# The FFN's inner sum on VectorE, and all of p_lo on GpSimd

### Which function is being tuned?

```python
xn = layernorm(x)
# attention: q, k, v = xn with w_q, w_k, w_v (16, 64, 128)
a = softmax(where(causal, -inf, (q @ k.T) * scale))
att = (a @ v).reshape(n, t, -1) @ w_o
# FFN: M = 64 units, INNER = 16 inner units for each
s = xn @ Win + bin_
h = relu(s[..., None] * W1 + b1)            # (8, 512, 64, 16)
g = einsum('btmh,mh->btm', h, W2) + b2      # the sum that the change moves
out = x + att + g @ Wout + bout
```

### What was edited?

VectorE no longer makes p_lo of chunk 0; GpSimd makes all five chunks. GpSimd's FFN function is gone, and so is the tile ft. VectorE runs the inner units instead, one scalar_tensor_tensor each (fg = fr * w2 + fg), at the end of the place that follows the relu's; the first unit is a tensor_scalar with the bias. ScalarE's wait for a free fr buffer counts accordingly. The FFN takes spots (1, 3), (1, 4), then three spots in slots 2 and 3 and two in slots 4 to 7; a spot in place 4 falls on place 0 of the next slot for VectorE.

```diff
-    LOW_POOL, LOW_DVE = (1, 2, 3, 4), (0,)
+    LOW_POOL, LOW_DVE = (0, 1, 2, 3, 4), ()
...
-        FFN_STEPS = 2 * INNER - 1
+        FFN_STEPS = INNER
...
 # GpSimd
-            def ffn(n, u):
...
-                pool.tensor_scalar(ft[:, :], fr[:, u % 2, :], w2s[:, u:u + 1], 1.0, ALU.mult, ALU.mult).then_inc(ffn_step, 1)
...
-                pool.tensor_tensor(fg[:, :], fg[:, :], ft[:, :], ALU.add).then_inc(ffn_step, 1)
...
 # ScalarE, hidden(n, u)
-                if positive(FFN_STEPS * n + 2 * u - 3):
-                    act.wait_ge(ffn_step, FFN_STEPS * n + 2 * u - 3)
+                if positive(FFN_STEPS * n + u - 1):
+                    act.wait_ge(ffn_step, FFN_STEPS * n + u - 1)
...
 # VectorE
+            def ffn(n, u):
+                dve.wait_ge(relu_done, INNER * n + u + 1)
+                if u == 0:
+                    V.tensor_scalar(fg[:, :], fr[:, 0, :], w2s[:, 0:1], b2s[:, 0:1], ALU.mult, ALU.add).then_inc(ffn_step, 1)
+                    return
+                dve.wait_ge(ffn_step, FFN_STEPS * n + u)
+                V.scalar_tensor_tensor(fg[:, :], fr[:, u % 2, :], w2s[:, u:u + 1], fg[:, :], ALU.mult, ALU.add).then_inc(ffn_step, 1)
...
 # VectorE, body, after the job reads of a place
+                        if c == 0 and slot == 0 and not first:
+                            for u in ffn_at(PAIRS - 1, CH - 1):
+                                ffn(n - 1, u)
+                        for u in ffn_at(slot, c - 1) if c else ffn_at(slot - 1, CH - 1):
+                            if u == 0 and not first:
+                                dve.wait_ge(job_done, at["O", -1] + 1)
+                            ffn(n, u)
 
             def epilogue():
+                for u in ffn_at(PAIRS - 1, CH - 1):
+                    ffn(NB - 1, u)
```

More of the change, by code:

```diff
@@ L213, in transformer_block @@
         fs = sb("fs", [P, HALF], f32)
-        ft = sb("ft", [P, HALF], f32)
         fr = sb("fr", [P, 2, HALF], f32)
@@ L398, in p_low @@
                 pool.tensor_tensor(p_lo[:, p % 2, s], p32[:, p % 2, s], p_hi[:, p % 2, s], ALU.subtract).then_inc(p_lo_pool, 1)
-            def ffn(n, u):
[L402 to L409, removed]
-                pool.tensor_scalar(ft[:, :], fr[:, u % 2, :], w2s[:, u:u + 1], 1.0, ALU.mult, ALU.mult).then_inc(ffn_step, 1)
-                pool.wait_ge(ffn_step, k + 1)
-                pool.sem_inc(pool_on, 1)
-                pool.tensor_tensor(fg[:, :], fg[:, :], ft[:, :], ALU.add).then_inc(ffn_step, 1)
             def prologue():
@@ L420, in body @@
             def body(n, first, last):
-                table = numbered(n, first, last)
-                at = {(kind, which): k for row in table.values() for kind, which, k, _, _ in row}
                 for slot in range(PAIRS):
@@ L428, in body @@
                             p_low(PAIRS * n + slot + 1, slot + 1, c - 1)
[L429 to L433, removed]
             batches(pool, prologue, body, lambda: None)
```

### What does the profiler show before the change?

One profiled execution on the slowest core, in us unless ns is written; L12 is line 12 of the kernel. 1 busy time (PEld: TensorE's weight loads), 2 busy tenths in 40 slices (PEclk: granted clock), 3 DMA queues, 4 the chain that ended last, 5 costly groups with the idle time before them and its releaser, 6 DMA issues.

```text
span 662.1 us, 21333 instructions
## 1 busy us (share of the span) xinstructions
PE 605.4 (91%) x7312; PEld 418.3 (63%) x7312; DVE 592.7 (90%) x1885; ACT 550.0 (83%) x1043; POOL 458.5 (69%) x521
## 2 busy tenths in 40 slices
PE   2458999999999999999999999999999999999684
PEld 1125676677757776677767776677766676667552
DVE  5887999999989999999999999899999999899832
ACT  3238998889989898889988899789988899789771
POOL 3005697758876697658876598668877598667882
PEclk9679999999999999999999999999999999999998
DMA  9442443244324343344334343434344244433200
GB/s 257 99 95 51 97 98 79 68 98 114 77 71 97 83 113 77 87 96 102 77 83 98 82 102 77 98 81 98 81 98 95 67 101 94 97 73 92 49 1 17
DMA packets 67596, 58.28 MB, mean 88 GB/s; under 512 B 8608, under 2 KB 67104, under 8 KB 67488
## 3 DMA queue, kind: packets, MB, share of 16 engines
q1 hardware_dynamic: 67488, 56.91, 35.9%
HBM read 4.32 MB, written 2.10 MB: 10 GB/s over the span
## 4 chain that ended last, share of the span: by engine, by line
PE 46%; DVE 38%; issue 7%; SPq 3%; POOL 3%; ACT 1%; DMA 0%; DVEq 0%; POOLq 0%; ACTq 0%
PE job L725 15%; PE score L725 12%; DVE approx L628 12%; PE y L725 9%; PE approx L725 5%; DVE qk L598 4%; DVE y L655 4%; DVE mx L628 3%; DVE mx L635 3%; DVE yT L601 3%; DVE p_lo L648 3%; DVE v_lo L594 3%; PE job L760 3%; POOL p_lo L398 1%; SPq L294 1%
## 5 line engine op out<-in xcount | busy, mean ns | idle before, releaser
L398 POOL TENSOR_TENSOR p_lo<-p,p_hi 128x512 f16<-128x512 f32 x256 | 309.2, 1213 | 139.3 <-ACT p_hi L483 139.3
L628 DVE CUSTOM_DVE_ANT_0 approx<-approx,maskb 128x512 f32<-128x512 f32 (+3 forms) x512 | 242.7, 506 | 24.3 <-PE approx L725 22.6
L476 ACT ACTIVATE p<-score 128x512 f32<-128x512 f32 x320 | 192.5, 602 | 56.2 <-PE score L725 50.2
L725 PE MATMUL score<-stack 128*128 128x512 f16 (+7 forms) x1024 | 222.0, 301 | 0.5 <-ACT p L476 0.4
L483 ACT ACTIVATE p_hi<-p 128x512 f16<-128x512 f32 x320 | 204.1, 638 | 1.7
L725 PE MATMUL y<-v_hi,p_hi 128*128 128x65 f16 x1280 | 149.4, 194 | 6.7 <-POOL p_lo L398 4.9
L725 PE MATMUL y<-v_lo,p_hi 128*128 128x64 f16 x1280 | 149.6, 194 | 0.0
L725 PE MATMUL y<-v_hi,p_lo 128*128 128x65 f16 x1280 | 149.5, 193 | 0.0
L725 PEld LDWEIGHTS y<-v_hi,p_hi 128*128 128x128 f16 x1280 | 120.0, 97 | 26.3 <-POOL p_lo L398 6.5
L725 PE MATMUL approx<-stack 128*128 128x512 f16 (+3 forms) x512 | 123.1, 303 | 9.5 <-DMA stack<-qk 6.0
L725 PEld LDWEIGHTS y<-v_lo,p_hi 128*128 128x128 f16 x1280 | 118.5, 98 | 8.0
(11 more groups left out here) (78 smaller groups left out, 959.4 us busy)
## 6 DMA issues: line engine op xcount, KB each, us to landing
stack<-qk SPq DMA_DIRECT2D x384, 128.0 KB, 2.4
xs<-x_dram SPq DMA_DIRECT2D x8, 256.0 KB, 5.6
out_dram<-res SPq DMA_DIRECT2D x8, 256.0 KB, 2.7
stack<-mrow SPq DMA_DIRECT2D x64, 2.0 KB
w_raw<-wqT_dram SPq DMA_DIRECT2D x1, 512.0 KB, 3.8
w_raw<-wkT_dram SPq DMA_DIRECT2D x1, 512.0 KB, 6.0
w_raw<-wvT_dram SPq DMA_DIRECT2D x1, 512.0 KB, 7.0
w_raw<-wo_dram SPq DMA_DIRECT2D x1, 512.0 KB, 8.3
```

What stands on the lines that cost most here:

```text
L398: pool.tensor_tensor(p_lo[:, p % 2, s], p32[:, p % 2, s], p_hi[:, p % 2, s], ALU.subtract).then_inc(p_lo_pool, 1)
L476: nc.scalar.activation(p32[:, p % 2, c * 512:(c + 1) * 512], score_bank[(CH * p + c) % 2][:, :], ACT.Exp, scale=SCALE).then_inc(exp_done, 1)
L628: last = V.tensor_tensor_reduce(src[:, at:at + w], src[:, at:at + w], maskb[:, T - w:T], 1.0, LOWEST, ALU.add, ALU.max, mx[:, b, h * TT + ...
L725: return nc.tensor.matmul(o, l, r, start=start, stop=stop)
```

### What were the times without the change?

| what | before |
|---|---|
| time, median of 3 | 663.2 us (662.7 to 664.8) |
| profiled execution, its time | 663.93 us |
| its span | 662.1 us |
| PE busy | 605.4 us (91%) |
| DVE busy | 592.7 us (90%) |
| ACT busy | 550.0 us (83%) |
| POOL busy | 458.5 us (69%) |
| chain that ended last | PE 46%, DVE 38%, issue 7%, POOL 3% |

### Did it help?

The edit cost 6.3% of the run time.

The changed kernel takes 705.4 us, the kernel before 663.6 us in the same comparison: a ratio of 1.063, with a 95% interval of 1.060 to 1.066. The kernel became 42 us slower. One batch shows the same: the first unit of the inner sum starts at 72.0 us in the first batch before and at 598.4 us in the last, after at 74.7 and 639.7 us. Over seven batches that is 75.2 us each before and 80.7 us after, and eight times the difference is 44 us.

A forecast was written before the change was run, and what follows sets the result against it. TensorE was taken to bound the kernel, with VectorE right behind: 1.3 + 0.34 - 0.62 = 1.0 us more per batch, 8 us in eight, less 2 us at the ends, gives 669 us; 8 times in 10 between 660 and 677 us.

The forecast's parts named there:

- TensorE sets the pace: Mid-run, TensorE is busy 9.40 of 9.40 us in slots 2 and 3, waiting for VectorE only 1.3 us per batch.
- VectorE stands right behind it: VectorE is 9.18 and 9.27 us busy in slots 2 and 3, finding room only later, 8.32 of 9.40 in slot 6.
- VectorE has nothing to give: In slots 2 to 5 VectorE has at most 0.1 to 0.2 us free; slots 2 and 3 each get +0.65 us.
- 0.48 us for a multiply-add: Price of each of VectorE's 16 new multiply-adds per batch, from a 128x256 f32 operation with a bias column at 480 ns.
- the sum by slots: VectorE's change per slot: 2 and 3 +0.65 us, 4 and 5 +0.17, 0 and 1 -0.31; 1.0 us more per batch.
- slots 6 and 7, which the prediction left at nothing: VectorE gets +0.17 us in slots 6 and 7, which their room takes up.
- p_lo of chunk 0 as 0.79 us given back to VectorE: One p_lo of 790 ns per slot leaves VectorE and is set against the multiply-adds it gains.
- GpSimd's new freedom buys little: GpSimd falls to five p_lo, 6.1 us per slot, but TensorE shows no wait for GpSimd in the batch read.
- Its rival: Multiply-add about 0.39 us, VectorE's sum equal, half of TensorE's 1.3 us waits per batch gone: 658 us; faster given 0.18.

### Why was the prediction wrong?

The measured outcome, 705.4 us against 663.6, has one main cause: VectorE's new multiply-adds stand still while a GpSimd p_lo runs. Each takes 953 ns in the mean and 469 ns where it meets none. With GpSimd's p_lo cut from 512 to 32 columns, and VectorE's list unchanged, all of them took 473 to 484 ns, VectorE's busy time fell from 650.3 to 576.3 us, and the kernel took 649.3 us. With the multiply-adds cut to 16 columns instead, they still took 688 ns in the mean and the kernel 681.4 us.

Point by point:

- The prediction said that TensorE sets the pace, that VectorE stands right behind it, and that slots 2 and 3, with three multiply-adds each, are where VectorE has nothing to give. That held, and it is where the time was lost. In one such stretch of 22 us in the changed kernel, TensorE was busy for 17.5 us and VectorE for 21.8, and TensorE's waits in a batch were almost all for the row maxima that VectorE makes: 4.8 us, where it was 1.3.
- It took 0.48 us for a multiply-add, from an operation of the same shape and type. This is the step that failed. As the operation's own length the figure was good, within 11 ns. As the time that it takes from VectorE it was half of the truth, because the row it came from reads PSUM and so had never been held by GpSimd, while a multiply-add has both inputs in SBUF. With 0.953 in the same sum slots 2 and 3 pay 3 x 0.953 - 0.79 = 2.07 us each, slots 4 and 5 1.12 us and slots 0 and 1 0.16 us, 6.7 us per batch in place of 1.0. The batch really grew by 80.7 - 75.2 = 5.5 us, so the sum by slots was a fair one, a little high. By the starts of VectorE's y operation, in the mean of six batches, slots 2 to 5 grew by about 7 us where this sum has 6.4, and slots 6 and 7, which the prediction left at nothing, gave back 1 to 2 us.
- It counted p_lo of chunk 0 as 0.79 us given back to VectorE in every slot. Moved alone, with the FFN's sum still on GpSimd, that p_lo took 31 us from VectorE's busy time, and not the 50 that its 64 instances had taken, in part because the operation on the row maxima was held longer (612 ns in the mean against 540). The kernel became 1.2% slower, 672.0 us: TensorE waited 7.9 us for GpSimd's p_lo (4.9 before) and 16.3 us for the maxima (14.5 before). What VectorE is given back turns into time only where no other wait takes its place.
- It said that GpSimd's new freedom buys little. True as far as it went: in the changed kernel TensorE waits 0.3 us for p_lo in all. But GpSimd's work was looked at only as something that others wait for by a semaphore, and not as something that stops VectorE without one.
- Its rival, a multiply-add of 0.39 us and a kernel of 658 us, was on the wrong side. With GpSimd's p_lo cut short the kernel took 649.3 us, below even that, but with a multiply-add of 0.476 us and not 0.39, so this nearness bears out nothing of the rival's reason.

The sign was in the trace of before, in rows that were read for their means alone. VectorE's own p_lo, also with both inputs in SBUF, took 687 ns in the median but 1135 ns at the longest, and the operation on eight columns of maxima 170 ns at the shortest and 967 ns at the longest, while every operation with an input in PSUM kept its length to within about a tenth. In the kernel before:

```profile
L648 DVE TENSOR_TENSOR p_lo<-p,p_hi x64: 681/687/1135, 53.9 to 636.7; 128x512 f16<-128x512 f32 x64
```

```profile
L635 DVE TENSOR_SCALAR mx<-mx x64: 170/302/967, 30.2 to 626.8; 128x8 f16<-128x8 f32 x64
```

The Trainium skill, "SBUF — State Buffer", section "Who interferes with whom", says that a VectorE instruction with two SBUF inputs contends with a GpSimd instruction that reads SBUF, and that the second to come is blocked until the first has finished. This case agrees: 42 multiply-adds that began inside a p_lo ended 0.27 to 0.29 us after it.

One thing is left open. The run with the short p_lo also freed the operation on the maxima, which TensorE waits for, and the two gains were not told apart there. That operation stood still before as well, 540 ns in the mean against 417 in the changed kernel, so it doesn't explain the growth. A layernorm operation (xn, 32 instances) is held longer than before, 567 ns in the mean against 404, which is 5 us of VectorE in all, where the multiply-adds' stops are 120 x 0.484 = 58 us. But where it and a multiply-add follow on each other, as at 324.88 us (1.15 us) and 326.54 us (1.23 us) of the changed kernel, the stops add up.

### What carries over to other kernels?

When work moves between GpSimd and VectorE, ask of each VectorE operation where its inputs lie: with both in SBUF it costs what is left of the GpSimd instruction that it meets, however few its columns, and a little more (here 0.28 us at 256 columns and 0.03 us at 16). The tensor_scalar operations of this kernel, with one input in SBUF, were held in the same way. Price a new operation by a row with operands in the same memories, and read its shortest, median and longest length, since a wide spread without a semaphore is a stop. In the changed kernel the two seem to meet by design: 84 of the 120 multiply-adds begin inside a p_lo, and the relu that feeds the one and the p_hi that starts the other come from the same engine in the same place. No run tested another order.

### What did the runs show of the hardware?

The stop goes both ways. Sixteen p_lo of the changed kernel that began 0.05 to 0.23 us into a multiply-add took 1.26 to 1.45 us in place of 1.16, while the multiply-add kept its own length, as in these two lines of the timeline, VectorE's and GpSimd's:

```profile
267.47 0.47 DVE L634 SCALAR_TENSOR_TENSOR fg<-fr,w2s,fg 128x256 f32<-128x256 f32 x1
267.58 1.38 POOL L397 TENSOR_TENSOR p_lo<-p,p_hi 128x512 f16<-128x512 f32 x1 [0.82 <-ACT p_hi L461]
```

Where the multiply-add had begun only 0.02 us ahead by the profile, eight times, it was the multiply-add that stood still, for 1.45 to 1.46 us in all.

Three VectorE operations with a single SBUF tensor as input, all of the form tensor_scalar, are held too: the one on eight columns took 172 ns in the median and 1174 at the longest in the changed kernel, and 171 to 241 ns with GpSimd's p_lo cut short; the first unit of the inner sum, a multiplication by one column and a bias, took from 404 to 1267 ns, and the layernorm's xn from 333 to 1287 ns. The Trainium skill, "VectorE: DVE Perf Modes", section "Mode 2×_2P — use both read ports for one tensor", tells of a mode in which such an operation streams two halves of its one SBUF tensor through both read ports; the rows agree that these operations are held, while which mode they ran in no row here shows.

TensorE's granted clock fell after the engine had had gaps. Stretches of the changed kernel:

```profile
core 0: us, PE busy (x) PEld busy (x) DVE busy (x) ACT busy (x) POOL busy (x), PEclk, DMA share, GB/s
...
333.00:337.00 4.00, 3.29 (x35) 1.88 (x31) 3.97 (x12) 3.32 (x8) 1.49 (x2) 1.00 0.28 66
337.00:341.00 4.00, 2.62 (x19) 1.67 (x20) 3.93 (x9) 2.05 (x4) 2.31 (x2) 0.74 0.00 0
341.00:345.00 4.00, 4.00 (x54) 3.24 (x53) 3.70 (x12) 2.96 (x6) 1.23 (x2) 0.84 0.38 90
```

From 320 to 337 us TensorE was idle for 3.5 us; over the 8 us from 337 it was granted 0.74 and 0.84 of its clock, which means the lower of its two levels, 1.2 in place of 2.4 GHz, for part of them; the kernel before kept 1.00 in every stretch of its middle that was read. By those rows that is 0.26 x 4 + 0.16 x 4 = 1.7 us of full clock in this batch, an upper bound of what it cost, since TensorE waited for VectorE in part of it. It comes after the waits and is not their cause. The 42 us are not owed to the clock either: with four relu buffers in place of two, so that ScalarE no longer waited for a multiply-add, the mean granted clock of the run was 0.977, against 0.965 in the changed kernel, and the time was nearly the same, 704.3 and 705.4 us.
